# Attention over a long context: three operations and the weight pieces of part 3 at other steps

### What does this kernel compute?

```python
def reference(x, ctx, mask, ...):     # x (2, 256, 512), ctx (2, 4096, 512), f32
    x = x + cross_attention(layernorm(x), ctx, mask)   # 16 heads of 128, 4 key/value heads
    x = x + differential_attention(layernorm(x))
    x = x + ffn(layernorm(x))         # ternary weights, 2048 hidden
    return x

def cross_attention(h, enc, mask):
    q = rmsnorm((h @ Wq + bq).heads(16)); k = rmsnorm((enc @ Wk + bk).heads(4)); v = (enc @ Wv + bv).heads(4)
    probs = softmax(q @ k.T / sqrt(128) + mask)
    return (probs @ v).merge() @ Wo

def ternary_quant(w, g=64):           # per group of 64 weights
    scale = clip(mean(abs(w)), 1e-8)
    return clip(round(w / scale), -1, 1) * scale
```

### Which lines change?

In part 3, J comes at step 3 of the next unit (was 1), O at step 6 (was 4) and Z at step 7 (was 5). The 12 pieces of part 3 begin at steps 0, 4, 8, ... (was 1, 5, 9, ...), so the group sum Qc, five steps behind, comes at places 5 and 1 of a unit (was 6 and 2). The filler matmuls `b12` ahead of the last Z in the list move along with it, from step 61 to step 63 of the part. Operations, sizes and buffers are the same.

```diff
--- before.py
+++ after.py
@@ -117,7 +117,7 @@
     ternary_lag = {"Qb": 3, "Qc": 5, "Qd": 6, "Qe": 7, "Qf": 8, "Qg": 11}
     per_part = PIECES // PARTS
     ternary_begin = ([p * STEPS + 13 * j // 4 for p in range(PARTS - 1) for j in range(per_part)]
-                     + [(PARTS - 1) * STEPS + 4 * j + 1 for j in range(per_part)])
+                     + [(PARTS - 1) * STEPS + 4 * j for j in range(per_part)])
 
     def ternary(step):
         for what, lag in ternary_lag.items():
@@ -166,7 +166,7 @@
                 order.append(("U", part, u))
             if n + 2 < STEPS:
                 order.append(("H", part, n + 2))
-            if e == (1 if last else 4) and u >= 1:
+            if e == (3 if last else 4) and u >= 1:
                 order.append(("J", part, u - 1))
             if e == 6 and u + 1 < UNITS:
                 order.append(("A", part, u + 1))
@@ -176,9 +176,9 @@
             if not last:
                 add(part + 1, early.get(n, ""))
             else:
-                if e == 4 and u >= 1:
+                if e == 6 and u >= 1:
                     order.append(("O", part, u - 1))
-                if e == 5 and u >= 1:
+                if e == 7 and u >= 1:
                     add(part, "b12" if u == UNITS - 1 else "")
                     order.append(("Z", part, u - 1))
                 add(part, {STEPS - 5: "c0", STEPS - 1: "n0"}.get(n, ""))
```

### Where does the old version spend its time?

One profiled execution on the slowest core, in us unless ns is written; L12 is line 12 of the kernel. 1 busy time (PEld: TensorE's weight loads), 2 busy tenths in 40 slices (PEclk: granted clock), 3 DMA queues, 4 the chain that ended last, 5 costly groups with the idle time before them and its releaser, 6 DMA issues. The chain is left out here.

```text
span 908.2 us, 14778 instructions; the slowest of 8 cores (902.6 to 908.2 us)
## 1 busy us (share of the span) xinstructions
PE 848.1 (93%) x4926; PEld 673.7 (74%) x4926; DVE 613.2 (68%) x1456; ACT 492.6 (54%) x1016; POOL 416.6 (46%) x478
## 2 busy tenths in 40 slices
PE   7979999999999999999999999999998898889897
PEld 6757687777786877777878777778676676668785
DVE  4765777887556877875668778756688787743433
ACT  3454378776323878753248787542576565621411
POOL 2356128984431388843313889333135444520012
PEclk9999999999999999999999999999999999999989
DMA  8626123233010222330103232301023322220730
GB/s 232 209 82 185 35 70 94 76 105 111 24 36 23 83 81 76 105 110 24 36 24 88 76 95 92 105 24 36 27 90 106 105 82 82 70 106 1 215 112 7
DMA packets 42203, 75.83 MB, mean 84 GB/s; under 512 B 4560, under 2 KB 16848, under 8 KB 41104
## 3 DMA queue, kind: packets, MB, share of 16 engines
q1 hardware_dynamic: 42128, 74.89, 27.1%
HBM read 64.26 MB, written 10.62 MB: 82 GB/s over the span
## 5 line engine op out<-in xcount | busy, mean ns | idle before, releaser
L609 PE MATMUL x_ps_s<-x_kT_hi,x_q 128*128 128x512 f32 x512 | 214.5, 423 | 10.0 <-DVE x_max_new L961 6.9
L976 DVE TENSOR_TENSOR x_pT_lo<-x_ps_pT,x_pT_hi 128x512 fp32r<-128x512 f32 x256 | 175.9, 687 | 69.4 <-ACT x_pT_hi L799 68.2
L799 ACT CAST x_pT_hi<-x_ps_pT 128x512 fp32r<-128x512 f32 x256 | 149.9, 586 | 133.1 <-PE x_ps_oT L634 124.0
L622 PE MATMUL x_ps_pT<-all_ident,all_p 128*128 128x128 f32 x1024 | 154.2, 273 | 3.2 <-DVE x_pT_lo L976 3.2
L622 PEld LDWEIGHTS x_ps_pT<-all_ident,all_p 128*128 128x128 f32 x1024 | 127.0, 141 | 38.0 <-DVE x_pT_lo L976 6.6
L784 ACT ACTIVATE all_p<-all_p,x_max_new 128x1024 f32<-128x1024 f32 x128 | 147.6, 1153 | 5.8 <-DVE x_max_new L961 5.7
L609 PEld LDWEIGHTS x_ps_s<-x_kT_hi,x_q 128*128 128x128 f32 x512 | 96.9, 189 | 38.1 <-DVE x_max_new L961 9.2
L634 PE MATMUL x_ps_oT<-x_pT_hi,x_v_hi 128*128 128x512 f32 x256 | 122.0, 476 | 2.4 <-ACT x_oT L805 2.4
L961 DVE CUSTOM_DVE_ANT_0 all_p<-x_ps_s,all_mask,x_max_mid 128x512 f32<-128x512 f32 x128 | 94.6, 743 | 14.2 <-PE x_ps_s L609 14.2
L634 PE MATMUL x_ps_oT<-x_pT_lo,x_v_hi 128*128 128x512 f32 x256 | 101.4, 396 | 0.0
L634 PE MATMUL x_ps_oT<-x_pT_hi,x_v_lo 128*128 128x512 f32 x256 | 101.1, 395 | 0.0
(11 more groups left out here) (224 smaller groups left out, 1685.6 us busy)
## 6 DMA issues: line engine op xcount, KB each, us to landing
x_q<-q_dram SPq DMA_DIRECT2D x30, 512.0 KB, 4.0
all_tw<-in_ffn_w SPq DMA_DIRECT2D x48, 256.0 KB, 2.9
x_c_in<-in_context SPq DMA_DIRECT2D x32, 256.0 KB, 3.1
ternary_dram<-x_tr SPq DMA_DIRECT2D x48, 128.0 KB, 2.8
all_p<-in_Wq SPq DMA_DIRECT2D x4, 1024.0 KB, 12.0
q_dram<-x_q SPq DMA_DIRECT2D x8, 512.0 KB, 2.9
all_mask<-in_mask SPq DMA_DIRECT2D x8, 512.0 KB, 7.5
x_c_in<-in_Wo SPq DMA_DIRECT2D x8, 512.0 KB, 3.8
```

What stands on the lines that cost most here:

```text
L609: last = nc.tensor.matmul(ps_s[n % 2][:, :], q[:, unit % 2, a, r * P:(r + 1) * P], b[:, u // QT, c * BANK:(c + 1) * BANK], start=(k == 0), ...
L622: last = nc.tensor.transpose(ps_pT[n % 2][:, r * P:(r + 1) * P], p[:, u % 2, r, e * P:(e + 1) * P], ident[:, :])
L799: nc.scalar.copy(pT_hi[:, n % 2, :], ps_pT[n % 2][:, :]).then_inc(pT_hi_done, 1)
L976: nc.vector.tensor_tensor(pT_lo[:, n % 2, :], ps_pT[n % 2][:, :], f32(pT_hi[:, n % 2, :]), ALU.subtract).then_inc(pT_lo_done, 1)
```

### How fast was the old version?

| | before |
|---|---|
| time, median of 3 runs | 911.47 us (910.66 to 912.24) |
| the profiled execution's own time | 910.17 us |
| its span, slowest core (core 5) | 908.2 us (all cores 902.6 to 908.2) |
| TensorE busy | 848.1 us, 93% |
| VectorE busy | 613.2 us, 68% |
| ScalarE busy | 492.6 us, 54% |
| GpSimd busy | 416.6 us, 46% |

### What did the forecast say?

The prediction took TensorE to bound part 3, with idle waits at the piece's matmul (9.7 us) and the projection (5.3 + 3.0 us). Its sum was 911.5 - 8 + 3.5 - 3 = 904.0 us, range 898.5 to 910.5.

### Did it help?

Faster: a run takes 0.89% less time than it did.

| | before | after |
|---|---|---|
| time, median | 911.51 us (910.66 to 912.24) | 904.09 us (903.34 to 904.73) |
| ratio | | 0.9911 (0.9894 to 0.9928) |
| the profiled execution's span, slowest core | 908.2 us | 902.6 us (core 7; all cores 895.5 to 902.6) |
| TensorE busy | 848.1 us, 93% | 849.7 us, 94% |

What follows compares the result with a forecast made beforehand.

Steps and rivals of the forecast that it cites:

- One more step between J and the piece covers the wait: Piece's matmul in part 3: a step takes about 2.4 us, the wait was 2.13 us; 8 of 9.7 us gained.
- O, now one step behind a piece, waits five times: O in the shared bank: may wait for VectorE's scale five times, charged 0.7 us each, 3.5 us.
- The projection's waits shrink by 3 us: Projection in part 3: O moves to step 6, without an exponential, so its rounding comes sooner; about 3 us less waiting.
- The 8.3 us that the forecast started from: TensorE's idle at the projection from 660 to 817 us, 5.3 + 3.0 us, waiting for the turned output's low half.
- end term: End of part 3: projection 6 moves behind the last two steps, with 2.36 us idle before it; called even.
- The sum has no other term inside part 3: Inside part 3: only -8, +3.5 and -3 us counted; no work added or removed, other parts keep their order.
- The end is even: End of part 3: about 1.4 us of the norm's 3.2 us chain uncovered, against about 1.3 us of idle gone.
- The way to a slower kernel that was named: O's five waits as long as the old six, projection's waits unshrunk, norm's 3.2 us uncovered: 913.0 us; slower, chance 0.10.

### Why the prediction came out right in its time, and wrong in two of its terms

The time forecast was 904.0 us, the time measured 904.1 us. The main cause of the gain is the spacing of the users of one PSUM bank: J (the transposes of a finished sum), O (the transposes of a unit's output, ahead of its projection Z) and the matmul of a weight piece. Before, the piece's matmul followed J's transposes by one step, and TensorE stood idle 9.7 us over six units until VectorE had copied the turned sum out. With two steps between them that wait is zero. Moving only the pieces, one step later, with J, O and Z where they were, gives the same spacing of J, piece and O and 902.6 us; moving only J, O and Z, or only the pieces one step sooner, puts two users of the bank into one step and gives 936.5 and 928.6 us.

Point by point:

- *One more step between J and the piece covers the wait, 8 of 9.7 us gained.* Right in mechanism, small by 1.7 us: all 9.7 us went.
- *O, now one step behind a piece, waits five times, 3.5 us in all.* Right: five waits, 3.0 us.
- *The projection's waits shrink by 3 us, because O leaves the step of an exponential.* The reason was wrong, and the size low. Inside part 3 they fell from 5.9 to 1.6 us, by 4.3 us. With O still in step 4 beside the exponential and only the pieces moved, they fell to 1.2 us: O's rounding had stood behind the piece's two operations on ScalarE. The 8.3 us that the forecast started from also held the 2.4 us of the last projection, which its end term reckoned with again.
- *The sum has no other term inside part 3.* Two more things moved there. The waits at the score tiles grew from 1.4 to 3.7 us. And TensorE's clock, which was in no term of the sum, had fallen once in this stretch on most cores before, at about 1.3 us a fall (159.2 us on cores without a fall, 160.5 us with one, 161.9 us with two), and did not fall in it after.
- *The end is even: 1.4 us uncovered against 1.3 us of idle that goes.* This step failed. The end of part 3 got 4.7 us longer (13.5 to 18.2 us, median of eight cores). Of this, 1.8 us is the layer norm's chain behind the last projection, which was foreseen at 1.4 us. Not foreseen was that J of unit 6 came to stand directly ahead of the next stage's setup operations on VectorE and ScalarE; the split of the last probabilities was held up behind them, TensorE waited 2.4 to 2.6 us, and on seven of eight cores worked on at a lower clock for a while (the eighth took 17.2 us, about 1 us less). Also, the 2.36 us of idle to be won had been read from the slowest core. Its end took 15.4 us before, because VectorE waited 1.90 us there for a small input of the next stage to arrive from memory; on five of eight cores nothing was waited for, the projection stood idle 0.4 us and the end took 13.4 to 13.5 us, so there was less to win. Putting the last unit alone back to its old steps brought the end to 13.4 us and the kernel to 900.4 us.

So the inside of part 3 (all but its last steps) gave 11.3 us (160.6 to 149.3 us) where 8 - 3.5 + 3 = 7.5 us was forecast, and the end cost 4.7 us where nothing was forecast. On the slowest cores of the two kernels the waits inside fell by 8.8 us (18.4 to 9.6 us) and TensorE's busy time by 2.3 us (141.9 to 139.6 us), so about 1.3 us of the miss is in the waits and most of the rest in the busy time, where the clock counts. The two errors, 3.8 and 4.7 us, nearly cancelled. That the sum met the measured time is chance. The way to a slower kernel that was named, long waits at O, did not occur at one step of distance; at no distance it did, 17.0 us.

### What carries over to other kernels?

When several operations share one buffer in a fixed order, write down the distances between them in steps around the whole cycle, and place them by the delay of the engine that empties it: here no distance cost 3.4 us a time on average, one step 0.6 to 1.6 us, two steps nothing. A shift of one partner alone changes two distances at once, so look at the other one before moving. Treat the last unit apart: there is no later work to cover its chain, and returning it to its old steps was worth half of what the whole change brought (3.7 against 7.4 us). Read an end over all cores: the slowest core's idle of 2.36 us before was a late input that five of eight cores did not wait for.

### What did the runs show of the hardware?

The clock of TensorE answered to short gaps. In the kernel with O and the piece in one step, an idle of 2.94 us was followed by about 6 us at the lower of the two levels (granted clock 0.50, 1.2 GHz, against 1.00 and 2.4 GHz), matmuls of 512 columns every 0.43 us, where they come every 0.23 us at the full clock. The Trainium skill, page "TensorE: Matmul & The Clock Gate", section "Part 1: The HAM clock gate", says that a monitor in hardware sets this clock by how busy the array has been of late; these rows agree, as the clock stood at 0.50 behind that idle. What the gap alone does not tell is whether the clock falls: the kernel before has two gaps of 2.13 us, and behind the first, ahead of the piece's matmul at 721.16 us, the matmuls slowed down to one in 0.43 us, while behind the second they came every 0.23 us. TensorE's timeline in the kernel before, the first and then the second:

```profile
724.10 0.63 PE L634 MATMUL x_ps_oT<-x_pT_lo,x_v_hi 128*128 128x512 f32 x1
724.53 0.63 PE L609 MATMUL x_ps_s<-x_kT_hi,x_q 128*128 128x512 f32 x1
...
766.33 0.38 PE L648 MATMUL x_ps_turn<-x_tabs,x_blocks 128*128 128x512 bf16 x1 [2.13 <-DVE x_oN L1001]
...
766.78 0.40 PE L609 MATMUL x_ps_s<-x_kT_lo,x_q 128*128 128x512 f32 x1
767.01 0.39 PE L609 MATMUL x_ps_s<-x_kT_hi,x_q 128*128 128x512 f32 x1
```

What made the difference between the two was not tried. What a fall cost is seen in the kernel before, whose cores had the same 9.7 us of waits at the bank: part 3 without its end took 159.2 us with no fall, 160.5 us with one and 161.9 us with two. The lower clock also explains why the kernels with two users of the bank in one step lost more than their waits. With J, O and Z moved alone, part 3 and its end took 24.7 us more, though the waits at the bank grew only from 9.7 to 22.3 us; TensorE's busy time for the same operations of part 3 grew from 142.0 to 152.3 us (core 4 of each), at a granted clock of 0.91 in place of 0.99.
